# A graph network's edge stage: messages in PSUM, the remainder behind the next multiplication, scatters four octets late, and block one-hots last in the sort step

**Trace summary.** How to read it: one execution, slowest core, us unless ns; L and a number is a source line. 1 busy time by engine, 2 the same in 40 slices (tenths; PEclk the granted TensorE clock), 3 DMA queues, 4 the chain that set the end, 5 groups by cost and what they waited for, 6 DMA issues and landing times. The chain is left out here.

```text
span 1866.9 us, 64008 instructions
## 1 busy us (share of the span) xinstructions
PE 1432.0 (77%) x21084; PEld 1205.7 (65%) x21084; DVE 1477.7 (79%) x6467; ACT 1082.3 (58%) x2282; POOL 1201.0 (64%) x1191
## 2 busy tenths in 40 slices
PE   4877888888788888788888884677748888888870
PEld 4654666676666667566667664577647777777770
DVE  9787999999999999999989996213077777777775
ACT  0233877777777777777677675560025555555550
POOL 6277777777777777777777777600026666666660
PEclk9999878778888777877777776788979999999995
DMA  6698555545655655655554555882547777777760
GB/s 235 202 319 254 158 171 170 172 146 167 177 156 170 172 158 166 174 160 155 178 167 146 176 178 218 288 285 97 220 126 226 220 224 223 227 223 228 222 185 13
DMA packets 276000, 352.47 MB, mean 189 GB/s; under 512 B 46072, under 2 KB 242826, under 8 KB 275844
## 3 DMA queue, kind: packets, MB, share of 16 engines
q1 hardware_dynamic: 241524, 294.33, 52.8%
q10 hardware_dynamic: 7200, 33.95, 5.0%
q0 software_dynamic: 27120, 22.03, 4.0%
HBM read 208.79 MB, written 141.34 MB: 188 GB/s over the span
## 5 line engine op out<-in xcount | busy, mean ns | idle before, releaser
L653 POOL DMA_INDIRECT records<-rec_r,pos_r x810 | 842.3, 1040 | 286.1 <-issue 236.9
L727 ACT ACTIVATE edges_or_nodes<-keys_or_work 128x1024 fp8e4<-128x1024 bf16 (+1 forms) x163 | 183.5, 1126 | 243.3 <-issue 136.4
L735 ACT ACTIVATE edges_or_nodes<-banks 128x1024 fp8e4<-128x1024 bf16 x325 | 312.6, 1015 | 2.4 <-PE banks L919 2.1
L911 PEld LDWEIGHTS banks<-keys_or_work 128*128 128x128 bf16 x1300 | 140.9, 122 | 263.5 <-DVE keys_or_work L1285 187.1
L911 PE MATMUL banks<-keys_or_work 128*128 128x128 bf16 x1300 | 181.1, 297 | 166.6 <-ACT keys_or_work L731 101.0
L1207 DVE SCALAR_TENSOR_TENSOR same<-brow_r,room_r,earlier 128x128 bf16<-128x128 f16 x810 | 276.0, 341 | 0.0
L1000 PE MATMUL banks<-arena 125*128 125x81 bf16 x3900 | 258.7, 199 | 11.8 <-DVE meta_or_parts L1441 10.0
L668 POOL TENSOR_TENSOR room_or_got<-room_or_got 128x256 f32<-128x256 f32 (+1 forms) x163 | 118.1, 725 | 227.3 <-ACT room_or_got L786 223.9
L919 PE MATMUL banks<-ident,keys_or_work 128*128 128x128 bf16 x2600 | 241.8, 266 | 29.3 <-ACT edges_or_nodes L735 29.1
L1285 DVE TENSOR_TENSOR keys_or_work<-iota_g,kcur 128x1024 bf16<-128x1024 bf16 x325 | 210.0, 688 | 64.1 <-ACT edges_or_nodes L727 36.9
L1003 PE MATMUL banks<-arena 125*128 125x32 bf16 x3900 | 251.2, 178 | 0.0
(11 more groups left out here) (199 smaller groups left out, 2691.8 us busy)
## 6 DMA issues: line engine op xcount, KB each, us to landing
arena<-ones_dram SPq DMA_DIRECT2D x325, 192.0 KB, 2.9
ones_dram<-edges_or_nodes SPq DMA_DIRECT2D x162, 384.0 KB
records<-blank ACTq DMA_DIRECT2D x50, 663.0 KB, 8.6
arena<-records SPq DMA_DIRECT2D x325, 102.0 KB, 3.0
arena<-adj_dram SPq DMA_DIRECT2D x39, 832.0 KB, 8.1
brow_r<-bucket_dram SPq DMA_DIRECT2D x162, 160.0 KB
edges_or_nodes<-records SPq DMA_DIRECT2D x54, 465.0 KB
adj_dram<-keys_or_work SPq DMA_DIRECT2D x162, 128.0 KB
```

What stands on the lines that cost most here:

```text
L653: pool.indirect_dma_start(reach, bass.IndirectOffsetOnAxis(ap=pos_r[:, r, c:c + 1], axis=0), rec_r[:, r, c, :], None).then_inc(stored[r], 16)
L727: nc.scalar.activation(wide_s[:, k, 0:of, 0:GROUP * LANES].rearrange("p u (s l) -> p u s l", s=GROUP), hot[:, 2 * k:2 * k + of, 0, :, :].r ...
L735: nc.scalar.activation(wide_s[:, k, p, GROUP * LANES:], turned_ps(p), ACT.Copy, saturate=False).then_inc(S["turn_copied"], 1)
L911: last = nc.tensor.matmul(counts_ps[:, PAIR_G * p + t // 2, :], hot[:, 2 * k + p, 1, :, t // 2 + t % 2 * 2], hot[:, 2 * k + p, 0, :, t // ...
```

**Starting point.**

- median of three runs: 1872.56 us (1868.09 to 1875.37)
- the profiled execution, its span: 1868.66 us, 1866.9 us
- busy share: PE, PEld, DVE, ACT, POOL: 77%, 65%, 79%, 58%, 64%
- DVE busy in 300 to 700 us (the sort stage): 369.03 of 400 us, granted clock 0.78
- PE, DVE, POOL busy in 1600 to 1700 us (the last stage): 81.54, 78.70, 67.21 of 100 us, granted clock 1.00

**Reference program.**

```python
gate = silu(edge_attr @ W1.T + b1) @ W2.T + b2
adapt = sum(emb[z[src]] * (emb[z[dst]] @ adaptW.T), axis=-1)
cw = where(d < 6, 0.5 * (cos(pi * d / 6) + 1), 0)
msg = (gate + adapt) * h[dst] * (cw * mult[dst])
agg = segment_sum(msg, src) / clip(segment_sum(mult[dst], src), 1e-8)
out = layer_norm(h + layer_norm(h + agg) * gamma + beta)   # the outer residual
```

**Change tried.** Messages of all octets but those of the last 25 groups go to banks 2 and 3 of PSUM, taken in turn. Those banks also hold sums that only the last 25 groups add to, so they are now cleared before the first scatter that needs them. The remainder of octet m - 1 is made behind the message of octet m. TensorE scatters octet m - 4 behind the gather of octet m; records and one-hots have 18 buffers in place of 14. In the sort step VectorE makes the key one-hots ahead of the block one-hots.

```diff
-BUFS = 14
+BUFS = 18
+        def msg_of(m):
+            of = len(octet(m)) * GROUP
+            if octet(m)[-1] // NB == GROUPS - 1:
+                return msg[:, m % 3, 0:of, :]
+            return bank(2 + m % 2, LANES, of * AW).rearrange("p (s f) -> p s f", f=AW)
...
-                nc.scalar.activation(part[:, m % PARTS, 0:of, 0, :], msg[:, m % 3, 0:of, :], ACT.Copy).then_inc(S["hi_made"], 1)
+                nc.scalar.activation(part[:, m % PARTS, 0:of, 0, :], msg_of(m), ACT.Copy).then_inc(S["hi_made"], 1)
...
-            clear_sums(range(2, 4))
+            HELD = (GROUPS - 1) * NB // 2
...
                 pe.wait_ge(S["part_made"], m + 1)
+                if m == HELD:
+                    pe.wait_ge(S["rest_made"], HELD)
+                    clear_sums(range(2, 4))
...
-            for m in range(OCTETS + 3):
+            for m in range(OCTETS + 4):
                 if m < OCTETS:
                     gather(m)
-                if m >= 3:
-                    scatter(m - 3)
+                if m >= 4:
+                    scatter(m - 4)
...
                 sort_step(it, k, odd, times, back=not (isinstance(it, int) and it == k == 0))
+                if not (isinstance(it, int) and it < LAG):
+                    make_hots(it, k, odd, times)
                 wait(dve, S["deg_done"], it * RING + k - 4)
                 put_blocks(it * RING + k + 2, (odd * RING + k + 2) % (2 * RING))
-                if not (isinstance(it, int) and it < LAG):
-                    make_hots(it, k, odd, times)
...
                 V.tensor_reduce(adcw_ps(m)[:, 0, 0:of], prod[:, v, 0:of, :], AX.X, ALU.add).then_inc(S["added"], 1)
-                if m:
-                    take_rest(m - 1)
                 dve.wait_ge(S["added"], m + 1)
...
-                V.tensor_tensor(by_group(msg[:, u, 0:of, :]), by_group(gated_r[:, v, 0:of, :]), got_ps(m)[:, :, :, 0:AW], ALU.mult).then_inc(S["msg_made"], 1)
+                V.tensor_tensor(by_group(msg_of(m)), by_group(gated_r[:, v, 0:of, :]), got_ps(m)[:, :, :, 0:AW], ALU.mult).then_inc(S["msg_made"], 1)
+                if m:
+                    take_rest(m - 1)
...
-                V.tensor_tensor(rest[:, m % 2, 0:of, :], msg[:, m % 3, 0:of, :], part[:, m % PARTS, 0:of, 0, :], ALU.subtract).then_inc(S["rest_made"], 1)
+                V.tensor_tensor(rest[:, m % 2, 0:of, :], msg_of(m), part[:, m % PARTS, 0:of, 0, :], ALU.subtract).then_inc(S["rest_made"], 1)
...
-                while couples < GROUPS and (couples + 1) * NB <= 2 * (m - 5):
+                while couples < GROUPS and (couples + 1) * NB <= 2 * (m - 6):
```

More of the change, by code:

```diff
@@ L1426, in make_msg @@
             def make_msg(m):
-                u, v, of = m % 3, m % 2, len(octet(m)) * GROUP
+                v, of = m % 2, len(octet(m)) * GROUP
                 w = 2 * m % BUFS
```

**Outcome.** Faster: a run takes 3.0% less time than it did.

The kernel takes 1815.45 us (median of four runs, 1812.0 to 1823.4) against 1872.63 us: a ratio of 0.9699, with a 95% interval of 0.9665 to 0.9734. That is 57 us less. The profiled execution has a span of 1810.3 us.

A forecast was written before the change was run, and what follows sets the result against it. A loop of waits was taken to bound the last stage and VectorE the sort stage: 1872.6 - 39 (last stage) + 1 (extra octet of drain) - 3 (sort stage) = 1832 us, range 1814 to 1858.

The forecast's parts named there:

- 39 us in the last stage: Last stage: a gain of 0.24 us an octet over 163 octets, 39 us, from shortening its loop of waits.
- 3 us in the sort stage: Sort stage: earlier key one-hots release TensorE and ScalarE sooner, saving part of 13.8 us of waits; counted as 3 us.
- In the sort stage VectorE is the limit in either order.: Sort stage: VectorE sets the pace with the old or new order of one-hots, so only 3 us was counted.
- the 13.8 us of VectorE's waits for ScalarE: Sort stage: waits for ScalarE's copy, 13.8 us, of which earlier key one-hots may save part.
- The loop of the last stage: Last stage: gather, copy, product, message, gather of the octet after next; 4.96 us before, 4.86 to 4.95 after, over two octets.
- Scattering four octets late takes that split off TensorE's path: Last stage: TensorE loses 66 us before the scatter to GpSimd's split; a scatter four octets late removes the split from its path.
- may shorten if VectorE reads the message from PSUM: Last stage: GpSimd's split, part of its 1.83 us an octet, may get shorter; no size was given.
- The forecast's way to a slower kernel: DMA holds the octet at 2.72 us and moved key one-hots delay 162 sort batches by 0.1 us: 1889 us; slower 0.04.

**Why the direction was right and the gain too small.**

**The forecast.** It was 1832 us (range 1814 to 1858), from 39 us in the last stage and 3 us in the sort stage; measured were 1815.45 us, at the fast end of the range. The main cause of the gain is the last stage: alone it brings 36.3 us (1834.50 against 1870.81), where the octet falls from 2.72 to 2.51 us. The rest is the order of the sort step: alone it brings 18.8 us (1852.02).

**The step that failed: "In the sort stage VectorE is the limit in either order."** VectorE was busy 92% there, and I took that for the limit. GpSimd was the limit: five stores of records a batch, of 1.04 us each with 0.30 us of issue between them, are 6.70 us, which is VectorE's batch of 6.70 us before. The profile's page does not count issue as busy, so GpSimd read 309.6 of 400 us, and what gave it away was the list of its waits: 6.7 us of 800 for other engines. With a fifth of the stores left out and VectorE's order unchanged, the kernel fell from 1870.16 to 1833.52 us and GpSimd waited 160 us in 800 for VectorE. So the 13.8 us of VectorE's waits for ScalarE that I priced were a symptom (with those stores left out they are gone), and 3 us was the wrong sum: with the order changed alone the stores fell to 1.004 us, 810 x 0.036 = 29 us in all, the last one ended 24.1 us earlier (1142.0 against 1166.15), and 18.8 us reached the end. VectorE gave some back: its busy time per batch rose from 735.6/119.6 = 6.15 to 749.6/120.8 = 6.21 us.

Why the stores are shorter is seen in the trace, not isolated. Before, the stores that overlap key one-hots took 1142 ns on average and the others 993 (of the 101st to the 600th); with the order changed alone both took about 1005. The timeline around 904 us before, and around 901 us after, has one such store each:

```profile
904.88 1.29 DVE L1285 TENSOR_TENSOR keys_or_work<-iota_g,kcur 128x1024 bf16<-128x1024 bf16 x2
904.92 1.47 POOL L653 DMA_INDIRECT records<-rec_r,pos_r  x1 [0.30 <-issue]
```

```profile
900.99 1.29 DVE L1295 TENSOR_TENSOR keys_or_work<-iota_g,kcur 128x1024 bf16<-128x1024 bf16 x2 [0.30 <-DVE pos_r L1270]
901.49 1.02 POOL L660 DMA_INDIRECT records<-rec_r,pos_r  x1 [1.04 <-DVE pos_r L1270]
```

Before, a store that starts 0.04 us into the one-hots takes 1.47 us. After, one that starts 0.5 us into them takes 1.02. Over the same 500 stores the start decides: before, those that began 0.03 to 0.13 us into a pair of one-hot instructions took 1.39 to 1.48 us (31 stores), those that began ahead of the pair 0.97 (66), those at about 0.6 us, where the second instruction starts, 0.96 (11), and those at 0.66 to 0.9 us 1.32 (36). With the order changed alone only 6 began in the last of these stretches, and the 8 that began at the start of a pair took 0.96. So the new order seems to help by moving the stores' starts against the one-hots; no run moved the starts alone.

**The loop of the last stage** was right: gather, copy, product, message and the gather of the octet after next, in two octets. It was forecast at 4.86 to 4.95 us and measured at 5.01. I had charged the remainder with 0.49 to 0.58 us of that loop; with the remainder alone put back between the reduction and the multiplications an octet took 2.67 us in place of 2.51, which is 0.32 us over two octets, and the kernel 1843.22 us, 28 us more.

**"Scattering four octets late takes that split off TensorE's path"** was right, but beside the other parts it was worth little. The 66 us that TensorE lost before the scatter was its largest wait before, and with the scatter three octets late again the kernel took only 6.4 us more (1821.83), with 33 us of those waits back in 300 us. The loop through the split, from one message to the third one after it, was 8.08 us before and 7.56 us in that run: the place of the message and of the remainder had shortened it already. A wait that goes shows up elsewhere in an engine which another loop holds.

**The place of the message was not priced.** I noted only that the split "may shorten if VectorE reads the message from PSUM". With messages in SBUF and all else kept, the kernel took 1843.15 us, 28 us more: the remainder, with both inputs in SBUF, grew from 558 to 820 ns. Either part alone left out, the message's place or the remainder's, gives back about 28 of 36 us, so they don't add up: with the remainder back the loop from message to gather holds the octet at 2.67 us, and with messages in SBUF VectorE, full for stretches, holds it there too. So it is partly luck that 39 us came near the 36.3: the forecast had no term for the message's place, without which most of the gain is gone. In the changed kernel the last 25 groups keep their messages in SBUF and go at 2.68 us an octet; they were slower before as well (2.79 against 2.72), so they prove nothing alone. The Trainium skill, page "SBUF — State Buffer", section "Who interferes with whom", says that a VectorE instruction with two SBUF inputs contends with a GpSimd instruction that reads SBUF, and that issue order decides who blocks; the trace agrees: behind the reduction the remainder stretched GpSimd's split (1097 ns against 904), and behind the message it is stretched itself (820 against 558).

**The rest.** The forecast's way to a slower kernel was that DMA, expected at a share of 0.88 in the last stage, would hold the octet. It went from 0.79 to 0.83, and no wait of TensorE's there was for DMA.

**What to carry to other kernels.**

Before calling an engine the limit, list what each engine waits for in that stretch: one that waits for no other engine is full, whatever its busy share, since issue time isn't counted. Here GpSimd waited 6.7 us of 800 for others and VectorE 18.6 (ScalarE, TensorE and DMA together), so the list raised the question, and taking work off GpSimd alone decided it. Price a change by the loop that closes, in octets or batches, and not by the largest wait: a wait can go and come back at another instruction. Where VectorE and GpSimd run side by side, try the place of an operand and the order of independent operations: here one was worth 28 us and the other 19 us.

**What the runs showed of the hardware that was not expected.**

Most indirect stores of 128 records took GpSimd 0.95 to 0.97 us, with 0.30 us of issue between two; those that began just behind the start of VectorE's comparison of two SBUF operands took up to 1.48 us, those that began just ahead of it 0.96. The same instructions in another order moved 19 us.

The mean granted clock of TensorE from 300 to 700 us was 0.78 before and 0.78 with the last stage alone changed, but 0.87 with the order of the sort step changed, alone or with the rest. TensorE's busy time fell from 333 to about 314 us of 400 with it. Why the clock rose is not shown. A shorter batch does not need it: with a fifth of the stores left out in the old order the clock was 0.81 and VectorE's batch 6.50 us, shorter than the 6.63 us after the change.
